# A gather waits for the step eight places back instead of the sixteenth, in iterations 16 to 35 of a graph layer

**Profile.** One profiled execution on the slowest core, in us unless ns is written; L12 is line 12 of the kernel. 1 busy time (PEld: TensorE's weight loads), 2 busy tenths in 40 slices (PEclk: granted clock), 3 DMA queues, 4 the chain that ended last, 5 costly groups with the idle time before them and its releaser, 6 DMA issues.

```text
span 3362.7 us, 60187 instructions
## 1 busy us (share of the span) xinstructions
PE 2945.4 (88%) x17948; PEld 2589.7 (77%) x17948; DVE 2237.4 (67%) x5979; ACT 994.2 (30%) x1689; POOL 2070.0 (62%) x2827
## 2 busy tenths in 40 slices
PE   0799986667799899999999989999999999989888
PEld 0577776566688788887888878888788888878778
DVE  7466667666776677676767767767667666666623
ACT  2333331001132333333323333233333332323244
POOL 2566666777766666666666666666666666666600
PEclk9999997888999999999999999999999999999999
DMA  9788998778888887878878888788888878878744
GB/s 261 254 288 287 299 293 252 242 231 256 265 276 251 258 268 237 273 251 261 266 236 277 250 254 264 232 276 253 257 253 258 266 247 255 265 248 265 225 151 143
DMA packets 638070, 852.74 MB, mean 254 GB/s; under 512 B 63579, under 2 KB 515497, under 8 KB 637607
## 3 DMA queue, kind: packets, MB, share of 16 engines
q1 hardware_dynamic: 495087, 536.50, 49.2%
q0 software_dynamic: 95776, 262.27, 26.9%
q10 hardware_dynamic: 46872, 50.02, 4.5%
HBM read 542.52 MB, written 314.58 MB: 255 GB/s over the span
## 4 chain that ended last, share of the span: by engine, by line
PE 64%; DMA 13%; issue 9%; DVE 7%; POOL 4%; ACT 1%; ACTq 1%; SPq 0%; POOLq 0%; DVEq 0%; PEld 0%; PEldq 0%
PE PS L1878 62%; DMA steps<-normed_nodes,steps 12%; POOL steps L798 3%; DVE steps L1459 2%; DVE h_low L1113 1%; PE PS L1948 1%; DVE feed L1113 1%; DVE steps L1413 0%; DMA step_sums<-steps 0%; DMA steps<-in_dst_dram 0%; ACT h_high L1002 0%; PE PS L1986 0%; ACTq L817 0%; DVE feed L1531 0%; ACT feed L1003 0%
## 5 line engine op out<-in xcount | busy, mean ns | idle before, releaser
L798 POOL DMA_INDIRECT steps<-normed_nodes,steps x1968 | 1951.1, 991 | 1032.5 <-PE PS L1878 407.8
L1459 DVE SCALAR_TENSOR_TENSOR steps<-steps,PS 128x256 f32<-128x256 f32 x1968 | 942.6, 479 | 801.7 <-PE PS L1878 747.6
L1878 PE MATMUL PS<-steps 128*128 128x128 f32 x7872 | 1185.7, 288 | 284.9 <-DMA steps<-normed_nodes,steps 133.1
L1878 PEld LDWEIGHTS PS<-steps 128*128 128x128 f32 x7872 | 1085.4, 200 | 388.6 <-issue 223.7
L1878 PE MATMUL PS<-bases_s,feed 128*128 128x256 f32 x1568 | 370.5, 380 | 1.2 <-issue 1.2
L1003 ACT ACTIVATE feed<-PS,bnc 128x512 f32<-128x512 f32 (+1 forms) x416 | 307.5, 751 | 185.6 <-PE PS L1878 181.8
L1413 DVE TENSOR_TENSOR steps<-steps 128x512 f32<-128x512 f32 x495 | 330.0, 687 | 4.3
L1878 PEld LDWEIGHTS PS<-bases_s,feed 128*128 128x128 f32 x1568 | 287.6, 191 | 36.2 <-issue 1.4
L1002 ACT ACTIVATE h_high<-PS,bnc 128x512 fp32r<-128x512 f32 (+1 forms) x208 | 156.7, 753 | 475.7 <-PE PS L1878 475.7
L1878 PE MATMUL PS<-w_one,feed 128*128 128x256 f32 (+1 forms) x980 | 291.9, 430 | 2.2 <-issue 2.2
L1010 ACT COPY feed<-feed 128x1024 f32<-128x1024 f32 x98 | 204.4, 2086 | 189.9 <-DMA feed<-step_sums 139.4
(11 more groups left out here) (230 smaller groups left out, 2933.4 us busy)
## 6 DMA issues: line engine op xcount, KB each, us to landing
step_sums<-steps SPq DMA_DIRECT2D x492, 512.0 KB
split_in<-expert_split SPq DMA_DIRECT2D x104, 1024.0 KB, 7.8
feed<-step_sums SPq DMA_DIRECT2D x392, 128.0 KB
steps<-step_types SPq DMA_DIRECT2D x126, 256.0 KB
steps<-normed_nodes,steps POOLq DMA_INDIRECT x1968
w_zero<-in_L_ffn_Wo_dram SPq DMA_DIRECT2D x52, 256.0 KB
w_one<-in_L_ffn_Wo_dram SPq DMA_DIRECT2D x52, 256.0 KB
mixbuf<-mix_hidden SPq DMA_DIRECT2D x50, 256.0 KB
```

What stands on the lines that cost most here:

```text
L798: pool.indirect_dma_start(out=ring[:, k, :], out_offset=None, in_=xnD, in_offset=bass.IndirectOffsetOnAxis(ap=idxc[:, u, k:k + 1], axis=0) ...
L1459: dve.scalar_tensor_tensor(acc[:, k % ACCR, :], acc[:, (k - 1) % ACCR, :], keepc[:, k:k + 1], PS[:, a:a + C], ALU.mult, ALU.add).then_inc( ...
L1878: return pe.matmul(o, a, b, start=start, stop=stop)
```

**Timings so far.**

| | before |
|---|---|
| median of 3 runs | 3357.38 us (3357.13 to 3360.37) |
| profiled execution, its time | 3364.46 us |
| profiled execution, its span | 3362.7 us |
| TensorE matmul busy | 2945.4 us (88%) |
| VectorE busy | 2237.4 us (67%) |
| GpSimd busy | 2070.0 us (62%) |
| chain of waits: matmuls of L1878 | 62% |
| chain of waits: landing of gathers | 12% |

**Task.**

```python
weight = jnp.einsum('rb,bio->rio', w_comp, bases)        # 32 relations from 8 bases
xw = jnp.einsum('ni,rio->nro', h, weight)
msg = xw[src, rel_type] * norm
out = jax.ops.segment_sum(msg, dst, num_segments=h.shape[0])
...
xn = _layernorm(x, axis=-1)
x = x + _L0_gnn_ref(xn, src, dst, ...) + _L0_mix_ref(xn[None], ...)[0]
x = x + _L0_ffn_ref(_layernorm(x, axis=-1)[None], ...)[0]
```

**Modification.** In iterations 16 to 35 the wait's value is higher by `RING - LEAD_ROWS`, which is 8: a gather goes once the eighth step back is done. Everywhere else the value is as it was.

```diff
 CALM_END, LIGHT_END = 16, 36
+LEAD_ROWS = 8
...
             def steps(it, u, calm=None):
                 pool.wait_ge(sem("idx_ready"), it + 1)
                 for k in range(UN):
-                    wait_apart(pool, "mm_done", it * UN + k + 1)
+                    wait_apart(pool, "mm_done", it * UN + k + 1 + (RING - LEAD_ROWS if calm is None else 0))
                     if calm is not None and k % 2 == 0:
                         pool.memset(hold[:, :], 0.0).then_inc(sem("held"), 1)
```

**After the run.** Run time went up by 0.91%.

| | before | after |
|---|---|---|
| median | 3358.87 us (10 runs, 3355.15 to 3363.76) | 3391.33 us (8 runs, 3379.04 to 3395.03) |
| ratio to before | | 1.0091, 95% interval 1.0079 to 1.0103 |
| profiled execution: time, span | 3364.46, 3362.7 us | 3398.97, 3397.2 us |
| waits of TensorE's matmuls for gathered rows, 500 us to the end of the stage | 64.6 us | 90.5 us |

The change makes the kernel slower: by 0.91% by the ratio, by 32.5 us by the medians. The "before" column has more runs than the table ahead of the prediction, as more were made beside those of the change.

The account below looks back on a forecast made before the run. The prediction took GpSimd's issue of gathers, one per 1.25 us, to bound iterations 16 to 35, and TensorE before and behind them. Its sum was 3357 + 10 + 6 = 3373 us, range 3362 to 3392.

Parts of the forecast that it names:

- the direction: Whole kernel: the change makes it slower, chance 0.84; within 0.2% 0.11, faster 0.05.
- what sets the pace: Gathers of iterations 16 to 35: GpSimd's issue is the bound, one gather per 1.25 us, TensorE busy 31 of 50 us.
- the first term: At TensorE's pause up to 564.1 us: eight rows fewer in store, at 1.25 us each, 10 us lost.
- nothing is regained: After the pause GpSimd issues without a gap; behind iteration 36 TensorE is the bound, so the 10 us stay lost.
- the second term: Loop of iterations 16 to 35: the wait binds at late landings and where mixing holds TensorE up, 6 us in all.
- the step from the landing to the freed gather: In the loop: 0.5 us of matmul, within a sum of 8.9 to 10.7 us against 10.0 us for eight gathers.
- the latest landing: In the loop: a pair's second gather takes 7.1 us until TensorE starts, at the worst 8.9 us.
- The way to the other side: Fewer rows in flight free DMA engines for step-sum stores, VectorE waits less, TensorE arrives earlier: 3348 us; chance of faster 0.05.

**Why the prediction was right and wrong.**

**The main cause.** GpSimd gathers rows ahead of TensorE, and near 560 us TensorE pauses, as it stands for VectorE; GpSimd uses the pause to fill its store. From there to iteration 36 the kernel runs at GpSimd's rate of issue, one gather per 1.25 us for the most part, so each moment in which GpSimd does not issue is lost for good. The wait for the eighth step back took away moments in two ways: 10.0 us because the pause left eight rows fewer in store, and 27.0 us of stops, each time that the eighth step back was done later than the 10.0 us in which eight gathers are issued. Together they are the 37 us by which that stage grew in the trace (371.8 to 408.9 us). The time of the kernel grew by 32.5 us by the medians, 0.91% by the ratio.

**Right: the direction, and what sets the pace.** The prediction took GpSimd's issue for the bound of the stage. With a small tile written ahead of every second gather, which makes a pair 3.11 us in place of 2.51, the kernel before took 97.6 us more, where 87 had been worked out. The stage runs from 522 to 939 us in the trace, and not from 535 to 950 as was said, which changes nothing in the sum.

**Right: the first term.** Eight rows of 1.25 us, 10 us, lost at TensorE's pause: 287 gathers had been issued by its end before, and 279 after. With twelve places back it was four rows, 5.0 us, and with 2.9 us of stops that gave the 7.9 us by which the stage grew. With the tighter wait in iteration 16 alone, the pause could fill the store as before and the time was the same (+0.05%, interval -0.1 to +0.2%).

**Right: nothing is regained.** With the tighter wait in iterations 16 to 19 alone the kernel took 0.58% longer, 18 us, and GpSimd had no further stop from 612 us on. From the end of the stage to the end of the span the trace of before has 2424.2 us and that of after 2423.5.

**Wrong: the second term, in its size.** The prediction said that the wait "mostly just fits" and put the stops at 6 us; in the trace of after they are 27.0, more than four times as much. That is why the rise of 32.5 us is twice the 16 forecast, and 3391.33 us lies only just within the range's 3392. Three errors are in it.

The first is the step from the landing to the freed gather, put at 0.5 us of matmul. GpSimd goes on 2.0 us after TensorE starts on the pair, as in the rows that the prediction quoted (564.14 and 566.12 us); in the trace of after it is 578.97 and 580.97, and 809.67 and 811.68. With it, a landing of 7.1 us makes 10.4 us and not 8.9, so that it does not fit, and one of 7.5 us stopped GpSimd with nothing else between.

The second is the latest landing: 8.9 us was taken for the worst, from two rows of the chain of waits. In the trace of before TensorE takes sixteen steps from 564.14 us on (64 matmul records), which is all that the sixteen-back wait can have left in store, and then stands until 580.57 us for the next pair. That pair was issued at 566.12 and 567.62 us, so its second gather took 13.0 us. The times of the pair's first gather and of TensorE's start stood in the quoted rows too. In the trace of after the like landing took 13.2 us and stopped GpSimd for 6.4 us more than usual. Behind it the longest landing in the chain of after is 7.7 us, so for the rest of the stage 8.9 was not too low.

The third is that landing and other work were compared with the 10.0 us one at a time. TensorE takes rows in pairs and has other matmuls between them; a wait of 3.7 us for rows and 5.7 us of the mix's matmuls within 12 us made one stop of 3.8 us. All stops but the 6.4 us came to 20.6 us, and of these only 2.5 followed a landing at once. With the eight-back wait in iterations 20 to 35 alone they showed without any shortage at the pause: +0.41%, 14 us. With GpSimd slowed, so that eight gathers take 12.4 us, the same wait in iterations 16 to 35 cost 12.0 us, and the stops later than 580 us shrank to 2.0 us.

**The way to the other side did not come.** Fewer rows in flight were to spare the stores and so VectorE's waits for them. VectorE's waits for stores, 5.6 us before between 560 and 980 us, are gone from the list of after, and the kernel is still slower: they were not what the stage stood on.

**The clock is not the cause.** The granted clock fell from 0.83 to 0.77 between 600 and 700 us. With the tighter wait in iteration 16 alone it was 0.76 there, and the time was that of before.

**Still open.** How much of the other 18 us of later stops is late rows and how much TensorE's other matmuls was not measured apart. Slowing GpSimd gave eight gathers more time, but also took load from the DMA engines (their share is 0.59 between 600 and 700 us, where the change has 0.72), so it does not say which of the two made the stops shrink. In the run of iterations 20 to 35 the stage grew by 10.8 us in the trace and the time by 14 us; that difference is within the interval (9 to 19 us). Each split into rows and stops is read from one trace of each kernel.

**What to carry to other kernels.**

Where the issuing engine sets the pace, a tighter gate has to be judged by its tail and not by its median. Take the time that the allowed number of requests takes to issue, and hold against it the sum of the latest landing, the consumer's own time until it frees the next request (2.0 us here, where 0.5 had been assumed) and its longest stretch of other work; each excess is lost in full. Look for the latest landing behind a pause, in the consumer's first long wait, and not among the typical rows of the chain. And count what a pause leaves in store: a shorter lead loses the rows not prefetched, each at the issuer's period, but only as many as the issuer would have got out in the pause: eight here, three with the slowed issuer.

**What the runs showed of the hardware.**

The landing of one 128 KB gather varied widely within a stage: from 2.8 to 7.7 us in the chain of waits of after and up to 8.9 in that of before, but 13.2 us right behind the pause. It was 12.4 us in the kernel whose GpSimd did not stop in the pause. In the windows of after around it the DMA engines had been idle to a good part and then were full:

```profile
560.00:566.00 6.00, 3.79 (x18) 3.56 (x19) 5.41 (x15) 1.15 (x2) 1.50 (x2) 0.50 0.36 105
566.00:580.00 14.00, 4.97 (x29) 4.79 (x29) 4.11 (x9) 0.55 (x2) 6.43 (x7) 0.62 1.07 162
```

The share goes from 0.36 to 1.07 while only 162 GB/s are moved, less than the 214 to 244 of the stage's later windows. The view of the DMA engines of after from 560 to 590 us, in 40 slices of 0.75 us, and SyncE's timeline show where:

```profile
DMA  0000893679999945988886699986317996599979
GB/s 0 0 11 0 304 340 96 91 208 299 248 273 325 84 22 37 90 26 44 53 86 81 105 247 272 303 328 240 128 38 194 362 321 149 212 262 320 325 146 221
```

```profile
565.37 0.36 SPq L565 DMA_DIRECT2D mixbuf<-mix_hidden  x1
565.78 0.42 SPq L700 DMA_DIRECT2D last_steps<-last_i  x1
```

From about 570 to 577 us the engines are mostly busy and move 22 to 105 GB/s. The one issue there that the window from 600 to 700 us does not have is the store of `last_steps`, 2 KB in all but written one word at a time, which is issued at 565.78 us. In all eight traces the longest landing of the stage, 11.8 to 13.3 us by the semaphores, is that of a gather issued within 2 us of this store; two loads of `mixbuf` are issued beside it. That the store makes the landing late is likely and was not tried.

The Trainium skill, in "DMA: Bandwidth & Descriptors", section "Anatomy of one DMA — SWDGE (gpsimd) path", gives a fit for a transfer issued by GpSimd, 2.0 us plus the bytes by 436 GB/s. An estimate by that page is 2.3 us for this gather. The chain of after has 2.8 us for the shortest, near to it, and up to 13.2 us from the gather's start to TensorE's matmul, with the queues loaded, and the measurement decides.

GpSimd's usual rhythm was 0.95 us for a gather and 0.30 us to the next, in the slowed kernel at a granted clock of TensorE of 0.67 and a DMA share of 0.59 as in the others. Some gathers take longer, up to 1.5 us: over the 289 of the stage the mean period before was 1.29 us (371.8 us by 289).
